# Selective scans: two of the four B rows of the second tile from a broadcast load, multiplied on GpSimd, and a new order of ScalarE's copies around Softplus

### What does this kernel compute?

```python
xs = stack([x_hw, x_wh, x_hw[..., ::-1], x_wh[..., ::-1]])      # rows, columns, and both backwards
x_dbl = einsum('kcd,bkdl->bkcl', x_proj_w, xs)
dts, Bv, Cv = split(x_dbl, [R, R + N], axis=2)                  # R = 12, N = 4
dt = softplus(einsum('kdr,bkrl->bkdl', dt_proj_w, dts) + dt_proj_b)
# per direction k, channel d, state n, along the pixels t:
h[t] = exp(dt[t] * A[d, n]) * h[t-1] + dt[t] * B[n, t] * u[d, t]
y[t] = sum over n of h[n, t] * C[n, t]
y = the four directions' y, turned back to one order, + Ds * u
```

### Which lines change?

Units of the second tile whose pass is by columns, and those without y, are marked `pool_b` (64 + 16 units). In them TensorE spreads only B rows 0 and 1. Rows 2 and 3 are loaded from DRAM in float32, broadcast over the 128 lanes (`bt`, six buffers, issued four units ahead), and GpSimd multiplies both by `du` in one instruction, right behind `du` itself. VectorE makes only the first of its two products. The decays of states 2 and 3 are written to banks 2 and 3 of `b_ps`, which have no second buffer: each waits for the scan of the same state one unit earlier, where the decays before waited for a scan two units earlier.

The stage before the scans stores the B and C rows in float32 too (`bc`), and the rows for the columns passes are turned along with dt's inputs, whose buffers now share their place with `bt`. In all 176 units ScalarE's second C copy and its copy of y move from behind or ahead of the pair of Softplus to between them.

```diff
                 sp.dma_start(d["dts"][:, b, :, px], xd[p][NBC:NBC + NDT, own]).then_inc(u_stored[p], DMA)
+                sp.dma_start(d["bc"][:, px], xd[p][0:NBC, own]).then_inc(u_stored[p], DMA)
...
 SEGMENTS, SIDES = 4, 2
+BY_POOL = 2
+BY_DVE = STATES - BY_POOL
...
+        self.pool_b = tile == 1 and (self.columns or not self.has_y)
+        self.spreads = BY_DVE if self.pool_b else STATES
         self.clears_hc = self.both and not self.columns and OUT_UNITS <= k < OUT_UNITS + 2
...
         zero = sb("zero", [LANES, 2])
-        turn_in = sb("turn_in", [SEGMENTS * 2 * RANK, L // SEGMENTS])
-        turn_out = [sb(f"turn_out{i}", [SEGMENTS * 2 * RANK, L // SEGMENTS // DTS_STEPS]) for i in range(2)]
+        bt = sb("bt", [LANES, BT_DEPTH, BY_POOL, UNIT])
+        turn_in = bt[0:DTS_ROWS + BT_ROWS, 0:4].rearrange("p i s x -> p (i s x)")
+        turn_out = [bt[0:DTS_ROWS + BT_ROWS, 4 + i].rearrange("p s x -> p (s x)") for i in range(2)]
         dts = [sb(f"dts{i}", [LANES, UNIT]) for i in range(DTS_DEPTH)]
...
-            return turn_out[m % 2][:].bitcast(BF16)[:, 0:L // SIDES // BCS_STEPS]
+            return turn_out[m % 2][0:2 * 3 * SIDES * 2 * STATES].bitcast(BF16)[:, 0:L // SIDES // BCS_STEPS]
...
                 body(near[0], x, near[1], near[2], near[3])
+        SHARED = [x for x in ALL if x.pool_b]
+        def bt_of(x):
+            return bt[:, x.shared % BT_DEPTH]
+        def da_of(x, n):
+            return b_ps[:, n] if x.pool_b and n >= BY_DVE else da[x.p][:, n]
...
+            def load_bt(x):
+                if x.shared >= BT_DEPTH:
+                    sp.wait_ge(scanned, (SHARED[x.shared - BT_DEPTH].n + 1) * STATES)
+                if x.columns:
+                    s, at = divmod(x.k * UNIT, STRETCH)
+                    first = DTS_ROWS + BY_POOL * (2 * s + x.direction // 2)
+                    rows = d["dts_turned"][first:first + BY_POOL, at:at + UNIT]
+                else:
+                    first = 2 * STATES * x.direction + BY_DVE
+                    rows = d["bc"][first:first + BY_POOL, x.k * UNIT:x.k * UNIT + UNIT]
+                sp.dma_start(bt_of(x), rows.unsqueeze(0).broadcast_to([LANES, BY_POOL, UNIT])
+                             ).then_inc(bt_loaded[x.shared % BT_DEPTH], DMA)
...
                 if x.n + BCS_DEPTH < len(ALL):
-                    sp.wait_ge(b_ready, (x.n + 1) * STATES)
+                    sp.wait_ge(b_ready, x.spread + x.spreads)
                     sp.wait_ge(c_ready, x.gives_after * 2)
                     load_bcs(ALL[x.n + BCS_DEPTH])
+                if x.n + BT_AHEAD < len(ALL) and ALL[x.n + BT_AHEAD].pool_b:
+                    load_bt(ALL[x.n + BT_AHEAD])
                 n = x.n - TILE_START - 1
...
                     pool.wait_ge(dbu_ready, (x.n - 1) * 2)
+                    pool.wait_ge(bt_ready, ALL[x.n - 1].shared)
                 nc.gpsimd.tensor_tensor(x.shaped(du[x.p][:]), x.shaped(dt[x.n % DT_DEPTH][:]), x.of_u(u),
                                         ALU.mult).then_inc(du_ready, 1)
+            def times_bt(x):
+                pool.wait_ge(bt_loaded[x.shared % BT_DEPTH], (x.shared // BT_DEPTH + 1) * DMA)
+                pool.wait_ge(du_ready, x.n + 1)
+                nc.gpsimd.tensor_tensor(bt_of(x), bt_of(x), du[x.p][:].unsqueeze(1).broadcast_to([LANES, BY_POOL, UNIT]),
+                                        ALU.mult).then_inc(bt_ready, 1)
...
                     times_u(x)
+                    if x.pool_b:
+                        times_bt(x)
                 if x.clears_hc:
...
                     times_u(after)
+                    if after.pool_b:
+                        times_bt(after)
                 if x.has_y:
...
             def times_b(x, q):
+                if x.pool_b and q:
+                    return
                 n = slice(2 * q, 2 * q + 2)
-                dve.wait_ge(b_ready, x.n * STATES + 2 * q + 2)
+                dve.wait_ge(b_ready, x.spread + 2 * q + 2)
                 dve.wait_ge(du_ready, x.n + 1)
                 nc.vector.tensor_tensor(b_ps[:, n], b_ps[:, n], du[x.p][:].unsqueeze(1).broadcast_to([LANES, 2, UNIT]),
-                                        ALU.mult).then_inc(dbu_ready, 1)
+                                        ALU.mult).then_inc(dbu_ready, 2 if x.pool_b else 1)
             def scan(x, n):
-                dve.wait_ge(dbu_ready, x.n * 2 + n // 2 + 1)
+                by_pool = x.pool_b and n >= BY_DVE
+                if by_pool:
+                    dve.wait_ge(bt_ready, x.shared + 1)
+                else:
+                    dve.wait_ge(dbu_ready, x.n * 2 + n // 2 + 1)
                 dve.wait_ge(da_ready, x.n * STATES + n + 1)
...
                     initial = h[1 - x.p][:, n, end:end + 1]
-                nc.vector.tensor_tensor_scan(x.run(h[x.p][:, n]), x.run(da[x.p][:, n]), x.run(b_ps[:, n]), initial,
+                nc.vector.tensor_tensor_scan(x.run(h[x.p][:, n]), x.run(da_of(x, n)), x.run(bt_of(x)[:, n - BY_DVE] if by_pool else b_ps[:, n]), initial,
                                              ALU.mult, ALU.add).then_inc(scanned, 1)
...
-            def softplus(*units):
-                nc.scalar.preload_act_table_set("softplus")
-                for x in units:
-                    act.wait_ge(raw_ready, x.n + 1)
-                    if x.n >= DT_DEPTH:
-                        act.wait_ge(du_ready, x.n - DT_DEPTH + 1)
-                        act.wait_ge(da_ready, (x.n - DT_DEPTH + 1) * STATES)
-                    nc.scalar.activation(dt[x.n % DT_DEPTH][:], raw_ps[:], ACT.Softplus,
-                                         bias=dt_bias[:, x.o:x.o + 1]).then_inc(dt_ready, 1)
-                nc.scalar.preload_act_table_set("natural_log_exp_and_others")
+            def softplus(x):
+                act.wait_ge(raw_ready, x.n + 1)
+                if x.n >= DT_DEPTH:
+                    act.wait_ge(du_ready, x.n - DT_DEPTH + 1)
+                    act.wait_ge(da_ready, (x.n - DT_DEPTH + 1) * STATES)
+                nc.scalar.activation(dt[x.n % DT_DEPTH][:], raw_ps[:], ACT.Softplus,
+                                     bias=dt_bias[:, x.o:x.o + 1]).then_inc(dt_ready, 1)
...
                 act.wait_ge(dt_ready, x.n + 1)
-                if x.n >= 2:
+                if x.pool_b and n >= BY_DVE:
+                    act.wait_ge(scanned, (x.n - 1) * STATES + n + 1)
+                elif x.n >= 2:
                     act.wait_ge(scanned, (x.n - 1) * STATES)
                 o = x.o * STATES + n
-                nc.scalar.activation(da[x.p][:, n], dt[x.n % DT_DEPTH][:], ACT.Exp, scale=a[:, o:o + 1],
+                nc.scalar.activation(da_of(x, n), dt[x.n % DT_DEPTH][:], ACT.Exp, scale=a[:, o:o + 1],
                                      bias=zero[:, 0:1]).then_inc(da_ready, 1)
...
                     start(x.tile)
-                    softplus(x, after)
+                    nc.scalar.preload_act_table_set("softplus")
+                    softplus(x)
+                    softplus(after)
+                    nc.scalar.preload_act_table_set("natural_log_exp_and_others")
                     decay(x, 0)
...
                     decay(after, 1)
+                steps = latest and x.n % 2 == 0
+                if steps:
+                    nc.scalar.preload_act_table_set("softplus")
+                    softplus(later)
                 copy_c(x, 1)
-                turn(x.n)
-                if latest and x.n % 2 == 0:
-                    softplus(later, latest)
                 if before:
                     take_y(before)
+                turn(x.n)
+                if steps:
+                    softplus(latest)
+                    nc.scalar.preload_act_table_set("natural_log_exp_and_others")
                 if not after:
...
                     raw_dt(after)
-                spread_b(x, 2)
-                spread_b(x, 3)
+                if not x.pool_b:
+                    spread_b(x, 2)
+                    spread_b(x, 3)
                 spread_c(x, 0)
```

More of the change, by code:

```diff
@@ L1322, in gate_and_scan_inputs @@
         parts_stored = [sem(f"parts_stored{i}") for i in range(PARTS_DEPTH)]
-        IN_DMAS, U_DMAS = 5, 3
+        IN_DMAS, U_DMAS = 5, 4
         VTAPS = 16
@@ L1856, in scan_units @@
     units = [Unit(t, o, k, passes) for t, passes in enumerate(tiles) for o in range(len(passes)) for k in passes[o][-1]]
-    gives = begun = added = products = 0
+    gives = begun = added = products = spread = shared = 0
     dts_loads, bcs_loads = [0] * DTS_DEPTH, [0] * BCS_DEPTH
@@ L1862, in scan_units @@
         x.dts_slot, x.bcs_slot = n % DTS_DEPTH, n % BCS_DEPTH
+        x.spread, x.shared = spread, shared
+        spread += x.spreads
+        shared += x.pool_b
         gives += x.has_y
@@ L1895, in selective_scans @@
         DTS_STEPS, BCS_STEPS = 4, 8
-        DTS_LOADS, BCS_LOADS, BCS_LOADS_FROM = 2 * SEGMENTS, 2 * 3 * SIDES, 12
+        BT_DEPTH, BT_AHEAD = 6, 4
+        DTS_ROWS, BT_ROWS = SEGMENTS * 2 * RANK, SEGMENTS * 2 * BY_POOL
```

(15 more changed lines are left out.)

### What did one profiled run look like?

The page is one execution under the profiler, slowest core; times in us unless marked ns, Lnnn a source line. Parts: engine busy times, 40 slices in busy tenths (PEclk is TensorE's granted clock), DMA queues, the critical chain, the costliest instruction groups (busy, mean ns, idle before and its releaser), DMA issues. The chain is left out here.

```text
span 3294.5 us, 33319 instructions; the slowest of 8 cores (3285.3 to 3294.5 us)
## 1 busy us (share of the span) xinstructions
PE 2538.5 (77%) x8064; PEld 1175.4 (36%) x8064; DVE 2862.4 (87%) x3323; ACT 2411.5 (73%) x3384; POOL 2077.4 (63%) x1461
## 2 busy tenths in 40 slices
PE   7999996399999968876747777776667767767768
PEld 3545444154445432222212222432123444444322
DVE  5999998789999819998878989998789999999968
ACT  5999996266666638987757888886578888888843
POOL 5899986145555447988755667995147555555743
PEclk9999997699999979997769999998789999999989
DMA  3222220334444324643327420003000000000147
GB/s 99 77 73 80 74 70 22 93 97 102 107 109 109 85 69 141 170 136 100 100 57 98 68 44 19 15 15 115 20 14 6 8 7 8 7 7 10 36 106 221
DMA packets 178910, 230.17 MB, mean 70 GB/s; under 512 B 41853, under 2 KB 91581, under 8 KB 176578
## 3 DMA queue, kind: packets, MB, share of 16 engines
q1 hardware_dynamic: 178722, 228.05, 27.1%
HBM read 124.74 MB, written 103.25 MB: 69 GB/s over the span
## 5 line engine op out<-in xcount | busy, mean ns | idle before, releaser
L2145 POOL TENSOR_TENSOR d_hc<-d_h,d_hc 128x512 f32<-128x512 f32 (+2 forms) x384 | 625.8, 1630 | 422.1 <-DVE d_h L2200 382.7
L2200 DVE TENSOR_TENSOR_SCAN d_h<-d_da,d_h,d_b_ps 128x512 f32<-128x512 f32 x680 | 841.2, 1267 | 18.5 <-issue 11.0
L2271 ACT ACTIVATE d_da<-d_dt,d_zero,d_a 128x512 f32<-128x512 f32 x704 | 517.6, 810 | 0.5
L2186 DVE TENSOR_TENSOR d_b_ps<-d_b_ps,d_du 128x1024 f32<-128x1024 f32 x352 | 426.0, 1210 | 71.5 <-PE d_b_ps L2365 55.5
L2405 PE MATMUL d_y_ps<-d_hc,d_ident 128*128 128x256 f32 (+1 forms) x1280 | 467.3, 489 | 11.2 <-POOL d_hc L2145 8.2
L299 POOL TENSOR_TENSOR a_qk<-a_qk,a_prod 128x512 f32<-128x512 f32 x264 | 336.3, 1274 | 51.1 <-ACT a_prod L530 31.9
L2365 PE MATMUL d_b_ps<-d_bcs,d_sel 128*64 128x512 bf16 (+1 forms) x960 | 236.1, 405 | 137.5 <-DVE d_h L2200 136.6
L2126 POOL TENSOR_TENSOR d_du<-d_dt,d_u 128x512 f32<-128x512 f32 x176 | 248.5, 1412 | 141.7 <-ACT d_dt L2262 78.1
L2351 PE MATMUL d_raw_ps<-d_dts,d_w_dt 128*64 128x512 f32 (+1 forms) x480 | 210.2, 678 | 165.1 <-ACT d_dt L2262 144.6
L2282 ACT COPY d_hc<-d_c_ps 128x512 f32<-128x512 f32 (+2 forms) x320 | 239.8, 749 | 99.9 <-PE d_c_ps L2365 99.2
L349 DVE SCALAR_TENSOR_TENSOR a_acc_ps<-a_raw,a_wdw,a_acc_ps 128x512 f32<-128x512 f32 x462 | 309.6, 747 | 0.0
(11 more groups left out here) (228 smaller groups left out, 5235.8 us busy)
## 6 DMA issues: line engine op xcount, KB each, us to landing
b_raw<-v SPq DMA_DIRECT2D x64, 288.0 KB, 6.0
a_x_in<-in_x SPq DMA_DIRECT2D x32, 384.0 KB, 3.8
x<-a_x SPq DMA_DIRECT2D x32, 384.0 KB, 3.0
v<-a_v_raw SPq DMA_DIRECT2D x32, 384.0 KB, 4.3
b_x<-x SPq DMA_DIRECT2D x32, 384.0 KB, 5.1
x<-b_x SPq DMA_DIRECT2D x32, 384.0 KB, 3.1
y<-b_y SPq DMA_DIRECT2D x32, 384.0 KB, 3.0
c_y<-y SPq DMA_DIRECT2D x32, 384.0 KB
```

The source lines that it names most:

```text
L2145: nc.gpsimd.tensor_tensor(c, states, c, ALU.mult).then_inc(hc_ready, 1)
L2186: nc.vector.tensor_tensor(b_ps[:, n], b_ps[:, n], du[x.p][:].unsqueeze(1).broadcast_to([LANES, 2, UNIT]), ALU.mult).then_inc(dbu_ready, 1)
L2200: nc.vector.tensor_tensor_scan(x.run(h[x.p][:, n]), x.run(da[x.p][:, n]), x.run(b_ps[:, n]), initial, ALU.mult, ALU.add).then_inc(scanned, 1)
L2271: nc.scalar.activation(da[x.p][:, n], dt[x.n % DT_DEPTH][:], ACT.Exp, scale=a[:, o:o + 1], bias=zero[:, 0:1]).then_inc(da_ready, 1)
```

### How fast was the old version?

| | before |
|---|---|
| time, median of 3 runs | 3297.71 us (3294.03 to 3302.38) |
| profiled execution's own time | 3296.32 us |
| span of the slowest core in it (core 5) | 3294.5 us (cores: 3285.3 to 3294.5) |
| VectorE busy | 2862.4 us (87%) |
| TensorE busy, matmuls | 2538.5 us (77%) |
| ScalarE busy | 2411.5 us (73%) |
| GpSimd busy | 2077.4 us (63%) |
| mean granted TensorE clock of that core | 0.917 of full speed |

### Did it help?

Faster: a run takes 2.5% less time than it did.

The kernel after takes 3215.37 us (median of 4 runs, 3214.44 to 3216.51), against 3297.4 us for the kernel before: ratio 0.9749, 95% interval 0.9726 to 0.9773, 82 us less. The prediction was 3232 us, 3203 to 3264. Some executions in the later runs were disturbed (one die or both at a lower clock); all times and ratios here leave them out, and stages of a disturbed profile are read on a core that was spared.

A forecast was written before the change was run, and what follows sets the result against it. The prediction took VectorE to bound the second tile, with three engines at 6.2 to 6.4 us a columns unit after the change. Gains of 41 us (columns units) and 24 us (units without y) gave 3297.7 - 65 = 3232 us, range 3203 to 3264.

The forecast's parts named there:

- its 65 us: Whole kernel: total gain, 41 us in the 64 columns units plus 24 us in the 16 units without y.
- VectorE sets the pace in the second tile: Second tile's columns passes: VectorE 97% busy, 7.39 us a unit; one product less leaves it about 6.2 us.
- Nothing of the new copy order: Units outside the columns passes and those without y: they keep their work, so the new copy order gains nothing.
- The columns unit: Second tile's 64 columns units: from 7.39 to about 6.75 us each, a gain of 0.64 us a unit, 41 us.
- the broadcast loads: Loads of B rows from DRAM, 512 KB a unit, some 80 GB/s: they should hide, DMAs being 3% busy.
- the allowance of 0.35 us: Columns unit: 6.75 us expected over GpSimd's 6.4, for ordered hand-offs and decays of states 2 and 3 one unit ahead.
- The units without y: Second tile's 16 units before the first y: from about 8.8 to 7.3 us each, 24 us gained.
- The rival: Columns units: GpSimd's product takes 3.6 us or more, late `bt` rows hold the scans, near 3310 us; slower given 0.04.
- The extra stores ahead of the scans: Stage before the scans: the extra stores cost a microsecond or two.

### Why was the prediction right, and which of its steps failed?

**The main cause: a VectorE product moved away and an order of copies that lets it count.** The 82 us are not VectorE's dropped product alone. With the product moved to GpSimd and ScalarE's copies in their old order the kernel took 3301.6 us, ratio 1.0017 to before; with the new order and no product moved about 3268 us, ratio 0.9915; with both 3215.4 us, ratio 0.9749. One part gains nothing in all, the other 28 us, both 82 us. In the 64 columns units, which give most of it, the passes took 480.8 us before, 503.6 us with the product alone, 462.5 us with the order alone and 428.2 us with both. In these passes the order frees the path through ScalarE and TensorE, and only then does VectorE's dropped product count. The prediction gave the order no time of its own, and its sum rested on the product alone, which by itself would have missed its 65 us wholly. That the total still came within the range, though the reason named for it was only half of the cause, was in part luck.

**"VectorE sets the pace in the second tile": half right, and the step that failed.** The prediction read it from a busy share of 97% in 100 us of the columns passes (96% over all of them). With the new order of copies alone the same VectorE work took 462.5 instead of 480.8 us in the columns passes, at 99%. The other 18 us were a second limit close behind: once in two units ScalarE made two Softplus between two table loads, waited for TensorE's matmuls between them (50.4 us in 33 waits), and left the copy of y until the end, for which TensorE waited (53.4 us in 31 waits) before its y sums and the B rows behind them. When the product left VectorE without that being cured, these passes took 503.6 us, with VectorE idle for over a fifth of them.

**"Nothing of the new copy order" outside the columns units: wrong.** The order alone shortened the first tile from 537 to 542 us to 525 to 528 us, and the whole change shows some 7 us there. On most cores it also made the 32 row units with y of the second tile some 4.5 us longer. Of its part in the columns units the prediction said only that the copies fill a wait that the new pace needs. The wait did shrink (50.4 to 18.9 us), but what the order is worth was far undersized. Putting the copy of y back behind the second Softplus cost 42 us of these passes, the second C copy ahead of the first Softplus 40 us, both 75 us, for 0.37 and 0.58 us of work once in two units. It is their place in the chain that costs, not their length. The C copy's place is also what shortened the first tile: with it ahead of the first Softplus that tile took 539 to 550 us.

**The clock was not thought of.** The change takes two matmuls a unit off TensorE. With the old order of copies the granted clock of the columns passes fell from 0.93 to 0.78 and the y sums of four matmuls behind TensorE's wait took 1.91 instead of 1.03 us. Giving TensorE the two B rows back, with nobody using them, brought the clock to 0.92 and made that kernel 22 us faster, 3279.2 us, with columns passes of 483 to 486 us instead of 503.6. So about a quarter of the 75 us that the old order costs these passes is the clock's; the rest stays at the clock of before. The whole change has the same matmuls as the slow kernel, without those waits, and its clock there is 0.90.

**The columns unit: 0.64 us forecast, 0.82 us measured** (52.6 us over 64 units). The engines' work was sized rightly: the product took 2.35 us on GpSimd as forecast, the scans kept their length, and the broadcast loads hid (all transfers of the passes came to 81 GB/s, and no engine waited there for a load). Oversized was the allowance of 0.35 us over GpSimd's 6.4 us, put down to hand-offs and to decays only one unit ahead. The unit takes 6.6 us. And the reason was wrong: GpSimd does not set the pace, for with half of its new product left out (1.08 of its 6.4 us a unit) the time stayed (ratio 0.9757). The single buffer of the decays shows no cost: no decay waited for a scan. Their place in PSUM is what the change needs: with them back in SBUF the scans with both inputs there took 2.3 to 2.55 us instead of 1.26, GpSimd's C products 1.73 us instead of 1.27, and the kernel about 3340 us. What limits the unit now was not isolated; ScalarE, 93% busy with 0.3 us of waiting a unit ahead of its Softplus, is the likely one.

**The units without y: right.** A gain of 1.5 us a unit, 24 us, was forecast since VectorE's second product stood behind TensorE's final sum of 3.67 us. VectorE did wait there for B rows before the change, 29.0 us in 10 waits of up to 4.0 us, and 1.0 us in one wait after it. The step of a unit went from 8.87 to 7.39 us, and the stage stayed short (147.5 us, against 171.7 before and 145.8 after) when only the copy order was undone, so this part is the product's.

**The rival did not come.** The prediction's other way was a GpSimd product slowed beside VectorE and the loads to 3.6 us or more, priced at 3310 us. That price was not the sum of its own terms: 7.65 us of GpSimd work a unit is 0.26 us over the 7.39 us of before, 17 us in 64 units, and with the 24 us of the units without y it would have come to some 3290 us. In the kernel as changed the product's mean was 2353 ns over all 80. A slowdown between the two engines did appear, with a time of 3340 us, as soon as a scan read both inputs from SBUF.

The total was forecast as 65 us and came as 82: the columns units and the units without y gave 78.5 us, the first tile some 7, and the row units of the second tile took 4.5 back. The extra stores ahead of the scans, forecast at a microsecond or two, cannot be seen: the scan stage begins at 1723 to 1729 us before and at 1722 to 1729 us after, over the cores.

### What carries over to other kernels?

A busy share of 97% does not prove that an engine is the limit: look for periodic waits among the other engines (here once in two units, 1.5 to 2 us each) before taking work off it, since a second limit may stand just behind. Where an engine of fixed order waits in the middle of a batch, put the work that others wait for into that gap. When work is moved from VectorE to GpSimd, keep one input of VectorE's concurrent instructions in PSUM, and when work leaves TensorE, read its granted clock in that stage again.

### What did the runs show that was not expected?

- Taking work off TensorE made a kernel slower: granted clock 0.78 and 3301.6 us without two unused matmuls a unit, 0.92 and 3279.2 us with them.
- A scan with both inputs in SBUF takes 2313 ns beside a busy GpSimd, and 1264 ns with its decays in PSUM; GpSimd's 128x1024 product goes from 2351 to 3109 ns with it. So on two cores; on the other six the scan takes some 2.54 us and that product stays at 2.35 us.
- The engine that was busiest, at 95%, could be spared 1.08 of its 6.4 us of work a unit with no effect on the time (ratio 0.9757 against 0.9749).
- The product on GpSimd costs the first tile, which has none of it, some 5 to 10 us (541 to 549 against 537 to 542 us in the old order, 526 to 536 against 525 to 528 us in the new one). Most of it fits a wait at the tile's end: the constants of the second tile need a small load (`skip`), for which VectorE waited 4 to 10 us in the kernel after and at most 1.6 us before. On the cores read above it landed 7.9 us after its issue where it took 3.3 us before; the first broadcast loads of `bt`, 512 KB each, are issued just ahead of it on the same queue. Issuing it earlier was not tried.
